# A graph layer with routed experts: first stage written out, roots on ScalarE, raw-row routing, expert weights loaded earlier

**Profiler page.** How to read it: one execution, slowest core, us unless ns; L and a number is a source line. 1 busy time by engine, 2 the same in 40 slices (tenths; PEclk the granted TensorE clock), 3 DMA queues, 4 the chain that set the end, 5 groups by cost and what they waited for, 6 DMA issues and landing times. The chain is left out here.

```text
span 3065.4 us, 59642 instructions
## 1 busy us (share of the span) xinstructions
PE 2570.7 (84%) x14583; PEld 1888.9 (62%) x14583; DVE 2100.6 (69%) x6072; ACT 1489.2 (49%) x4116; POOL 1833.0 (60%) x1929
## 2 busy tenths in 40 slices
PE   5978888878888887767889889888898763999998
PEld 4746655555655555655667667676676563666665
DVE  5456877777767777856777777787777683455555
ACT  2366776777767775554555455455554210221221
POOL 3277777777777774137777777777777455121111
PEclk8967878898878888888989898898889955999999
DMA  6765665666556663875555555555555265223220
GB/s 191 232 184 165 176 167 164 171 171 171 164 165 171 171 170 92 256 232 142 160 160 152 154 156 152 155 156 158 158 152 152 72 180 148 55 58 87 72 59 7
DMA packets 287215, 456.56 MB, mean 149 GB/s; under 512 B 75632, under 2 KB 201902, under 8 KB 286992
## 3 DMA queue, kind: packets, MB, share of 16 engines
q0 software_dynamic: 94800, 238.85, 28.7%
q1 hardware_dynamic: 175084, 199.83, 22.1%
q10 hardware_dynamic: 17108, 15.64, 1.7%
HBM read 374.20 MB, written 82.56 MB: 149 GB/s over the span
## 5 line engine op out<-in xcount | busy, mean ns | idle before, releaser
L1186 POOL DMA_INDIRECT conv_rows<-tab,idx_all x1664 | 1601.0, 962 | 538.1 <-issue 476.8
L1434 DVE TENSOR_TENSOR acc<-acc,ps_conv_pA 125x265 f32 (+1 forms) x1664 | 696.8, 419 | 337.5 <-PE ps_conv_pA L1543 211.3
L1543 PE MATMUL ps_conv_pA<-conv_wr,conv_hot 128*125 128x265 f32 x1664 | 600.0, 483 | 7.6 <-DVE acc L1434 3.4
L1543 PE MATMUL ps_conv_pA<-conv_rows,conv_hot 128*125 128x257 f32 x1664 | 563.9, 446 | 10.9 <-DVE acc L1434 8.6
L1543 PEld LDWEIGHTS ps_conv_pA<-conv_wr,conv_hot 128*125 128x125 f32 x1664 | 347.4, 228 | 116.4 <-issue 36.6
L1543 PEld LDWEIGHTS ps_conv_pA<-conv_rows,conv_hot 128*125 128x125 f32 x1664 | 325.0, 213 | 85.6 <-DVE acc L1434 31.6
L1220 ACT ACTIVATE conv_hot<-iota,dl_all 128x125 f32<-128x125 f32 x832 | 261.6, 385 | 103.3 <-PE ps_conv_pA L1543 100.7
L2222 POOL DMA_INDIRECT out_dram<-ye,who x64 | 79.2, 1237 | 385.6 <-DVE ye L2193 339.7
L1375 DVE TENSOR_TENSOR conv_wr<-conv_rows,ps_conv_pX 128x1056 f32<-128x1056 f32 x208 | 258.8, 1244 | 0.7 <-ACT ps_conv_pX L1229 0.7
L1371 DVE TENSOR_SCALAR conv_hot<-iota,dl_all,conv_ex 128x125 f32<-128x125 f32 x832 | 238.3, 360 | 3.4 <-issue 1.5
L2129 PE MATMUL ps_eY<-w,hTe 128*125 128x256 f32 x1024 | 224.8, 380 | 0.8 <-issue 0.8
(11 more groups left out here) (292 smaller groups left out, 3591.7 us busy)
## 6 DMA issues: line engine op xcount, KB each, us to landing
conv_dl_b<-step_dl SPq DMA_DIRECT2D x104, 512.0 KB
conv_rows<-tab,idx_all POOLq DMA_INDIRECT x1664
w<-in_L_ffn_w_dram SPq DMA_DIRECT2D x16, 1024.0 KB
z_d<-skip_out SPq DMA_DIRECT2D x50, 224.0 KB
z<-z_d SPq DMA_DIRECT2D x25, 448.0 KB
xbuf<-zeros SPq DMA_DIRECT2D x50, 162.5 KB
conv_flags<-step_flag SPq DMA_DIRECT2D x468, 8.1 KB
xr<-xbuf SPq DMA_DIRECT2D x16, 455.0 KB
```

The lines of the kernel that those rows point to most:

```text
L1186: pool.indirect_dma_start(out=rows[:, slot, k, :], out_offset=None, in_=table[:, :], in_offset=bass.IndirectOffsetOnAxis(ap=m.idx_all[:, n ...
L1434: dve.tensor_tensor(part, part, pA[(u * GROUP + k) % len(pA)][0:NODES_T, 0:W].rearrange("p (a c) -> p a c", a=1), ALU.add).then_inc(add_do ...
L1543: pe.matmul(pA[(u * GROUP + k) % len(pA)][0:NODES_T, 0:W], hot[:, k, :], rows[:, u % RING, k, 0:C] if folded else wr[:, q % 2, k % CHUNK, ...
```

**Timings so far.**

| what | before |
|---|---|
| median of 3 runs (lowest to highest) | 3069.75 us (3068.73 to 3071.4) |
| profiled execution: own time, span | 3067.14 us, 3065.4 us |
| PE, DVE, ACT, POOL busy | 84%, 69%, 49%, 60% |
| `prepare`, from the start to the first gather of the next stage | 0 to 151.29 us |
| `route`, first instruction to the next stage's first DMA issue | 2449.86 to 2580.51 us |
| DMA moved in the second slice of 76.6 us | 232 GB/s, engines 7 tenths busy |
| DMA moved in the 33rd slice, in `route` | 180 GB/s, engines 6 tenths busy |
| one table load of ScalarE (in `prepare`) | 1.28 us |

**Computes.**

```python
xn = _layernorm(x, axis=-1)                       # x: 6250 x 256
x = x + _L0_gnn_ref(xn, src, dst, ...) + _L0_mix_ref(xn[None], ...)[0]
x = x + _L0_ffn_ref(_layernorm(x, axis=-1)[None], ...)[0]
return x

# _L0_gnn_ref: two graph attention layers over 100000 edges sorted by dst (8 heads, then 1),
#              each with a skip term
# _L0_mix_ref: linear attention and an MLP of 768
def _L0_ffn_ref(h, gate_w, gate_b, w1, b1, w2, b2):   # 8 experts, 256 -> 1024 -> 256
    logits = x @ gate_w + gate_b
    probs = jax.nn.softmax(logits, axis=-1)
    idx = jnp.argmax(probs, axis=-1)
    pos = (jnp.cumsum(one_hot, axis=0) * one_hot).sum(-1).astype(jnp.int32) - 1
    kept = pos < C
    buf = jnp.zeros((E, C, D), dtype=h.dtype).at[idx, pos_safe].set(x, mode='drop')
    hmid = jax.nn.relu(jnp.einsum('ecd,edf->ecf', buf, w1) + b1[:, None, :])
    ybuf = jnp.einsum('ecf,efd->ecd', hmid, w2) + b2[:, None, :]
    return ybuf[idx, pos_g] * (prb * kept)[:, None]
```

**Modification.**

- `prepare`: the loops over pairs are written out. The step tables' work on VectorE is cut into pieces behind pairs 3 to 6 and 11 to 14 (it stood in two blocks, behind pairs 3 and 7). The gather stands behind pair 6, the tables' stores behind pair 17. The power on GpSimd becomes a square root on ScalarE, issued two pairs ahead, and a reciprocal on VectorE.
- `route`: rows are transposed before normalising. The gate's weights are centred once, and the logits of a group are multiplied by the reciprocal of the root. No normalised rows are written. Roots are taken a group at a time on ScalarE. The groups end at other pairs and their slots are found one to two pairs after their end; GpSimd scatters a whole group as soon as it has slots.
- Weights of the first two experts and all biases are loaded in `route`; `experts` loads weights from the third expert on, and no biases.

```diff
 # StepTables
+    def vector_piece(self, dve, p):
+        if p in (3, 4, 5):
+            self.vector_count(dve, 2 * (p - 3), 2 * (p - 2))
+        if p == 6:
+            self.vector_count(dve, 6, RT)
+            self.vector_steps(dve)
+        if p == 11:
+            self.vector_places(dve)
+        if p == 12:
+            self.vector_breaks(dve)
+        if p == 13:
+            self.vector_flags(dve)
+        if p == 14:
+            self.vector_links(dve)
 # prepare, SyncE
-                walk(nc.sync, turn, 4, (2,), (steps.sync_stores,))
+                for p in range(PAIRS):
+                    turn(p, p % 4, p // 4, p)
+                    if p == 17:
+                        steps.sync_stores(sp)
 # prepare, GpSimd
-                    pool.tensor_tensor(rstd[:, u, :], var[:, u, :], m.half[0:NODES_T, :].to_broadcast([NODES_T, 2]), ALU.pow
-                                       ).then_inc(rstd_ready, 1)
...
-                walk(nc.gpsimd, turn, 2, (3, 5), (steps.pool_gather,))
+                for p in range(PAIRS):
+                    turn(p, p % 2, p // 2, p)
+                    if p == 6:
+                        steps.pool_gather(pool)
 # prepare, VectorE
-                    dve.wait_ge(rstd_ready, p + 1)
+                    dve.wait_ge(std_ready, p + 1)
+                    me.done(dve.reciprocal(rstd[:, v, :], std[:, v, :]))
+                    me.wait()
...
-                walk(nc.vector, turn, 4, (1, 2, 6), (steps.vector_steps, steps.vector_flags))
+                for p in range(PAIRS):
+                    turn(p, p % 4, p // 4, p)
+                    steps.vector_piece(dve, p)
 # prepare, ScalarE
+                def root(p):
+                    act.wait_ge(var_ready, p + 1)
+                    act.activation(std[:, p % 2, :], var[:, p % 2, :], ACT.Sqrt).then_inc(std_ready, 1)
...
                 def turn(p, u, i, more):
                     me = Chain(act, own_act, p, 6)
+                    if p + 2 < PAIRS:
+                        root(p + 2)
                     if more:
                         take_turned(p + 1, 1 - u, i + u)
 # route
-    ENDS = (4, 9, 14, 18, 22, PAIRS)
+    ENDS = (2, 6, 11, 16, 21, PAIRS)
...
-    PICKED = {5: 0, 10: 1, 15: 2, 19: 3, 23: 4}
-    PLACED = {7: 0, 12: 1, 17: 2, 21: 3}
+    PICKED = {3: 0, 7: 1, 12: 2, 17: 3, 22: 4}
+    PLACED = {4: 0, 8: 1, 13: 2, 18: 3, 23: 4}
 # route, SyncE
+                    if p == 6:
+                        sp.dma_start(b1_rows[:, :], m.io["L0_ffn_b1"].rearrange("e (q p) -> (e q) p", p=P)).then_inc(b1_in, 16)
+                        sp.dma_start(m.b2[:, :, :].rearrange("p e d -> p (e d)"),
+                                     m.io["L0_ffn_b2"].rearrange("(a e) d -> a (e d)", a=1).to_broadcast([NODES_T, EXPERTS * D])
+                                     ).then_inc(expert_in, 16)
+                    if p in (9, 13):
+                        e = (p - 9) // 4
+                        sp.dma_start(m.w1[:, e], m.w1_flat[e * D:e * D + D, :].rearrange("(r p) f -> p r f", p=P)).then_inc(expert_in, 16)
+                    if p in (11, 15):
+                        e = (p - 11) // 4
+                        sp.dma_start(m.w2[:, e], m.w2_flat[e * FF:e * FF + FF, :].rearrange("(q p) d -> p q d", p=P)).then_inc(expert_in, 16)
 # route, GpSimd
-                    pool.tensor_tensor(m.acc[:, 2 * p:2 * p + 2, RSTD], var[:, p % 2, :],
-                                       m.half[0:NODES_T, :].to_broadcast([NODES_T, 2]), ALU.pow).then_inc(rstd_ready, 1)
...
+                for g in range(len(ENDS)):
+                    a, b = tiles(g)
                     pool.wait_ge(slots_ready, g + 1)
...
+                    for t in range(a, b):
...
+                        pool.indirect_dma_start(
 # route, VectorE
-                def normalise(p):
...
-                        dve.tensor_scalar(xn[:, p % 2, k, :], m.acc[:, t, 0:D], m.acc[:, t, MEAN:MEAN + 1], m.acc[:, t, RSTD:RSTD + 1],
-                                          ALU.subtract, ALU.mult).then_inc(xn_ready, 1)
...
+                    dve.wait_ge(std_ready, g + 1)
+                    me.done(dve.reciprocal(m.acc[:, a:b, RSTD], std[:, a:b]))
+                    me.wait()
                     dve.wait_ge(gate_done, ENDS[g])
...
+                    me.done(dve.tensor_tensor(raw[:, 0:n, :], pL[g % 2][0:NODES_T, 0:n * EXPERTS].rearrange("p (t e) -> p t e", e=EXPERTS),
+                                              m.acc[:, a:b, RSTD:RSTD + 1].to_broadcast(wide), ALU.mult))
 # route, TensorE
-                    pe.wait_ge(xn_ready, 2 * p + 2)
+                    pe.wait_ge(added, p + 1)
...
-                                               xn[:, p % 2, k, c * P:c * P + P], m.ident[0:NODES_T, 0:NODES_T])
+                                               m.acc[:, 2 * p + k, c * P:c * P + P], m.ident[0:NODES_T, 0:NODES_T])
 # route, ScalarE
+                def roots(g):
+                    a, b = tiles(g)
+                    act.wait_ge(var_ready, ENDS[g])
+                    act.activation(std[:, a:b], var[:, a:b], ACT.Sqrt).then_inc(std_ready, 1)
 # experts, SyncE
+                    if n % 2 == 0 and e >= 2:
+                        sp.wait_ge(y_ready, (2 * e - 2) * HT)
                         sp.dma_start(w1[:, v], m.w1_flat[e * D:e * D + D, :].rearrange("(r p) f -> p r f", p=P)).then_inc(w_in[v], 16)
                         sp.dma_start(w2[:, v], m.w2_flat[e * FF:e * FF + FF, :].rearrange("(q p) d -> p q d", p=P)).then_inc(w_in[v], 16)
-                        sp.dma_start(b1[:, v], m.io["L0_ffn_b1"][e:e + 1, :].rearrange("a (q p) -> p (a q)", p=P)).then_inc(w_in[v], 16)
-                        sp.dma_start(b2[:, v, :], m.io["L0_ffn_b2"][e:e + 1, :].to_broadcast([NODES_T, D])).then_inc(w_in[v], 16)
```

More of the change, by code:

```diff
@@ L258, in vector_ends, with vector_count @@
         dve.tensor_tensor(self.fin[:, :], self.crossed[:, :], self.tile_no[:, :], ALU.add).then_inc(self.fin_ready, 1)
+    def vector_count(self, dve, first, last):
+        me, edge_t = self.me, self.edge_t
+        if first == 0:
+            dve.wait_ge(self.fin_moved, 32)
+        for c in range(first, last):
+            if c:
+                me.wait()
+            me.done(dve.tensor_scalar(self.junk[:, :], self.fin_b[:, :], self.step_no[:, c:c + 1], None,
+                                      ALU.is_lt, ALU.add, accum_out=edge_t[:, c:c + 1]))
     def vector_steps(self, dve):
@@ L275, in vector_steps, with vector_places, vector_breaks, vector_links @@
         dve.sem_inc(self.tiles_known, 1)
+    def vector_places(self, dve):
+        me = self.me
+        dve.wait_ge(self.gathered, 16 * RT)
+        for c in range(RT):
+            me.done(dve.tensor_scalar(self.dl[:, c, :], self.rows[:, c, P + 1:ROW_E - 1], self.base[:, c:c + 1], -1.0,
+                                      ALU.subtract, ALU.max))
+    def vector_breaks(self, dve):
+        me, rows = self.me, self.rows
+        me.done(dve.tensor_tensor(self.flag[:, :, :], rows[:, :, P + 1:ROW_E], rows[:, :, P:ROW_E - 1], ALU.not_equal))
+        me.wait()
+        me.done(dve.tensor_scalar(self.dl[:, :, :], self.dl[:, :, :], float(NODES_T + 3), None, ALU.min))
     def vector_flags(self, dve):
         me = self.me
[L279 to L284, removed]
-        me.wait()
[L286 to L290, removed]
+        me.done(dve.tensor_scalar(self.flag[:, :, :], self.flag[:, :, :], -BIG, None, ALU.mult))
+        me.wait()
+        me.done(dve.tensor_copy(self.dl16[:, :, :], self.dl[:, :, :]))
+        me.done(dve.tensor_copy(self.link[:, :, 0], self.flag[:, :, 0]))
+    def vector_links(self, dve):
+        me = self.me
+        dl, flag, link, inside, cont = self.dl, self.flag, self.link, self.inside, self.cont
         me.done(dve.tensor_reduce(link[:, :, 1], flag[:, :, 1:P], AX, ALU.min))
@@ L444, in prepare @@
         var = sb(nc, scope, "var", [NODES_T, 2, 2])
-        rstd = sb(nc, scope, "rstd", [NODES_T, 2, 2])
+        std, rstd = sb(nc, scope, "std", [NODES_T, 2, 2]), sb(nc, scope, "rstd", [NODES_T, 2, 2])
         xn = sb(nc, scope, "xn", [NODES_T, 2, 2, D + 1])
@@ L525, in turn @@
                     more = at + 1 < PAIRS
-                    me = Chain(dve, own, p, 6 if more else 2, start.n if more else start.n + 4 * (PAIRS - 1))
+                    me = Chain(dve, own, p, 7 if more else 3, start.n if more else start.n + 4 * (PAIRS - 1))
                     v = u % 2
@@ L619, in _ @@
                 act.wait_ge(base_ready, 2)
+                root(0)
+                root(1)
                 take_turned(0, 0, 0)
-                over_pairs(nc.scalar, turn)
+                for p in range(PAIRS):
+                    turn(p, p % 2, p // 2, p + 1 < PAIRS)
 class Beside:
@@ L1781, in route @@
         inv = sb(nc, scope, "inv2", [NODES_T, NT])
-        xn = sb(nc, scope, "xn2", [NODES_T, 2, 2, D])
+        raw = sb(nc, scope, "raw_logit", [NODES_T, SPAN, EXPERTS])
+        std = sb(nc, scope, "std2", [NODES_T, NT])
```

(60 more changed lines are left out.)

17 lines of the change are left out of this document (7 added, 10 removed).

**After the run.** The kernel now needs 0.88% less time.

The kernel after takes 3041.43 us (median of 4 runs, 3040.11 to 3046.64) against 3069.24 us before (4 runs): a ratio of 0.9912, 95% interval 0.99 to 0.9925, or 27.8 us less. The forecast was 3035 us, in a range of 3021 to 3049.

What follows compares the result with a forecast made beforehand. Three stages lie end to end behind barriers, bounded by the DMA load in `prepare`, GpSimd's scatters in `route` and the rows' arrival in `experts`; savings of 14, 13 and 8 us sum to 35 us: 3035 us, range 3021 to 3049.

Steps and rivals of the forecast that it cites:

- term for the first stage: In `prepare`, table work goes under the transfers, 21 intervals at 3.6 to 3.75 us, last pair near 115: 14 us less.
- Routing, 13 us forecast: In `route`, GpSimd's scatters end the stage; its powers go and the first scatter comes sooner: 13 us less.
- the other half of the forecast's sentence: In `route`, first scatter some 18 us after the first sum instead of 31; VectorE's five pairs, about 15 us, match ten scatters.
- The small early group: In `route`, a first group of four tiles brings the first scatter some 18 us after the first sum instead of 31.
- The experts' start, 8 us forecast: In `experts`, rows issued at once, not after 6.3 us, and landing in perhaps 4 us for 6.05: 8 us less.
- The pace itself: In `prepare`, a much faster steady rate than 3.6 to 3.75 us a pair is hardly left by the traffic.
- The rival: In `prepare`, ScalarE table loads of 1.28 us twice a pair, pairs near 5.8 us, add 28 us: 3077 us; slower, chance 0.02.

**Why the prediction was right, and where it was not.**

The main cause of the 27.8 us is that the routing stage and the experts' start got shorter: with the whole first stage put back as before, the kernel still took 3050.5 us, 19 us under the kernel before (3069.8 in the same comparison). Within routing it was VectorE's lighter work on each pair, and to a smaller part its earlier groups, that brought the time; GpSimd's relief brought nothing by itself and little beside these. The total stayed inside the forecast's range although its term for the first stage was at least twice what the traces show, since the range was wider than that miss.

*Routing, 13 us forecast, 13.2 in the profiled pair and 10.9 by the mean of four traces.* The size was right, the reading of it in part wrong. The forecast said that GpSimd's scatters end the stage, that its powers fill 16 of the 91 us from first to last scatter, and that these go. They went, and waits for slots took their place: 16.6 us, with 89.7 us from first to last scatter for 90.0. Taken off GpSimd alone, in the kernel before, they made the kernel 0.19% slower: GpSimd waited 19.4 us for slots instead, and VectorE was 5 us later with its last slots, mostly for the 25 reciprocals put on it (4.3 us). Without these reciprocals there was little to gain either. Before, the fifth group's slots come 101.5 us after the stage's start; a gap of 1.2 us and 14 scatters at 1.5 us put the start of the last one at about 122 us, an estimate from these rows, and it came at 124.8. Left on GpSimd, in the kernel after, the powers cost some 1.5 us of routing (0.7 to 3.9 by the trace compared); the kernel took 3044.4 us, 21.7 less than the kernel before of the same comparison, so that the total leaves up to some 6 us open.

What carried the stage was the other half of the forecast's sentence, slots that come sooner. VectorE no longer normalises each pair, which before took

```profile
L1907 DVE TENSOR_SCALAR xn<-acc 125x256 f32<-125x256 f32 x50 | 20.2, 446 | 0.4 <-POOL acc L1864 0.4
```

and a pair takes it 2.28 us instead of about 2.9, as the sums of two pairs show, first before, then after:

```profile
2458.95 0.87 DVE L1889 SCALAR_TENSOR_TENSOR acc<-acc,inv,tin 125x256 f32<-125x256 f32 x2
2461.88 0.88 DVE L1889 SCALAR_TENSOR_TENSOR acc<-acc,inv,tin 125x256 f32<-125x256 f32 x2
```

```profile
2449.81 0.87 DVE L1946 SCALAR_TENSOR_TENSOR acc<-acc,inv,tin 125x256 f32<-125x256 f32 x2
2452.09 0.87 DVE L1946 SCALAR_TENSOR_TENSOR acc<-acc,inv,tin 125x256 f32<-125x256 f32 x2
```

The last slots come 92.1 us after the stage's start, for 107.3, and the fifth group's 84.9 us, for 101.5. After, GpSimd waits for the latter, and the 18 scatters behind them end the stage at 111.6 us: two queues run one behind the other, and the stage ends with the later one. Two kernels that both had the old groups and no powers on GpSimd show what the lighter pairs are worth, together with roots taken by groups: with normalising and a reciprocal for each pair the last scatter came 128.5 us after the stage's start, without them 116.8. The small early group, counted by the forecast at the first scatter, gave 10.6 us there and 3 to 5 us at the last.

*The experts' start, 8 us forecast, 7.2 measured.* The step held: the rows no longer stand behind weights and biases in the queue, are issued first and land in 4.74 us, for 6.05. Part of it is paid in routing, as the forecast said: with the weights of the first two experts loaded late again, and the biases still early, the experts' first matmul came 6.7 us later after the last scatter, and routing was 1.7 to 4.0 us shorter.

*The first stage, 14 us forecast, 3.3 in the profiled pair and 6.5 by the mean of the traces.* Here the step failed. The forecast put the table work of VectorE, which makes the tables of edge steps, under the transfers and let 21 pairs run at 3.6 to 3.75 us. The beginning went nearly so, at 4.0 us a pair: pair 9 starts 11 us earlier. Then the 15 intervals to the last pair took 63.7 us, 4.24 each, for 56.3 before, and gave 7.4 us back. Two things were missing in the sum. A piece of table work is not free where it stands: a pair of VectorE with its piece takes 4.0 to 4.8 us (45.84 to 50.65 us, say), longer than TensorE's 3.58, so TensorE waits behind it: even with the tables' stores moved to the end of the stage it waited 11 times between 38 and 130 us, 6.5 us in all. And the tables' stores at pair 17 stand ahead of a load of rows: one interval becomes 8.0 us, TensorE idles 3.62 us and then runs about 2.6 us longer on its next pair, in a stretch of 12 us with a granted clock of 0.72, and of 0.50, the lower level of 1.2 GHz, from 116.1 to 119.5 us. With the stores behind the last pair that stretch had a granted clock of 1.00 and the stage was 6.1 us shorter, though the time of the kernel, at 3042.3 us, did not fall. The pace itself, given as the traffic's, was TensorE's as much: with half of the Gram matrix left out the stage got 3.5 us shorter still, until VectorE held it.

*The rival did not come.* The forecast's case for a slower kernel was a table load twice a pair, if copies and roots on ScalarE needed different tables. The trace after has one load at the first copy of the first stage and one ahead of its 25 roots, and none between the roots and the copies; in routing, where roots and exponentials alternate, it has two for each of the six groups:

```profile
L2102 ACT ACT_TABLE_LOAD x6 | 7.7, 1283 | 0.1
L2097 ACT ACT_TABLE_LOAD x6 | 7.7, 1283 | 0.1
```

They lie in the idle time of ScalarE, which waits 69.7 us for TensorE in that stage. The Trainium skill, in ScalarE: Activation LUTs, section "Table sets: the hidden batching unit", says that cheap functions such as copy are in every set, while each set has one expensive anchor. By that, copies never force a switch and an exponential next to a root does; the trace agrees, with no load among 25 roots and 175 copies in the first stage, and 12 of 1283 ns in routing.

What stays open: whether the stores' 6 us in the first stage reach the end of the kernel, since the stages behind it vary by as much; whether the queue or the traffic of the stores held up the rows; and lighter pairs with the old groups and with the powers, which was not tried. There GpSimd's relief may be worth more than beside the new groups: with old groups, lighter pairs and no powers 84.2 us passed from first to last scatter, for 90.0 with the powers before.

**What to carry to other kernels.**

Where one engine prepares work and another carries it out, read both ends of the queue: a helper that looks busy between its real work may only be filling time in which it would wait, and relieving it moves nothing until its supplier gets faster. Small pieces of side work are free only where the pair with its piece stays shorter than the pair of the engine that sets the pace. A store that can wait may do better behind the loop than ahead of a load in the same queue: here that shortened its stage by 6.1 us, though the kernel's median did not fall.

**What the runs showed of the hardware.**

- A short stall of TensorE cost more than itself: after 3.62 us without work, the next pair's matmuls took 1.09, 2.79 and 2.92 us for 0.59, 1.48 and 2.00, with a granted clock of 0.50 from 116.1 to 119.5 us and of 1.00 again from 122.4 us.
- The same code in the same place varies: the convolutions took 2293.7 to 2301.3 us in nine traces, routing to its last scatter 111.6 to 114.8 us in four. A difference of 3 us between two traces says nothing by itself.
- Rows land later beside other loads: the experts' first rows landed in 4.74 us where no other load was issued ahead of them in that stage, and in 8.76 us behind two loads of weights.
